# Queries and keys side by side in DRAM, and a limit on how far ahead heads are fetched

## The edit

Parts of queries and keys stand side by side in one DRAM tensor, so that a row of a head's query part and the row of the key part that belongs to it are 4 KB in one piece. One transfer then fills both operands of a matmul. All three layers use one assignment of parts to rows; in the causal layer each cut now writes 6 copies of parts instead of 5. The constant rows of a slot in the other layers are filled by one transfer, not two. A head's fetch is planned only once its number is less than the number of heads with planned maxima plus 6. The model's cost of a fetch on SyncE goes from 1.4 to 0.9 us, and to 2.0 us in layer 1. `operands` is new.

```diff
+AHEAD = 6
+Q_AT = (slice(1, 4), slice(0, 6, 5), slice(4, 5))
+K_AT = (slice(0, 5, 2), slice(1, 6, 4), slice(3, 4))
-    "store": (("DVE", 0.7), ("SP", 0.7)), "fetch": (("SP", 1.4), ("DMA", 3.0)),
+    "store": (("DVE", 0.7), ("SP", 0.7)), "fetch": (("SP", 0.9), ("DMA", 3.0)),
+    ("fetch", 1): (("SP", 2.0), ("DMA", 3.0)),
...
-        if u % H == 0 and ("qkv", L, u // H) not in ended:
+        if UNITS * L + u >= P.total.get("unit", 0) // 8 + AHEAD or u % H == 0 and ("qkv", L, u // H) not in ended:
             return False
...
-        QD = nc.dram_tensor("q_parts", (B, 6, 128, 1024), BF16, kind="Internal").ap()
-        KD = nc.dram_tensor("k_parts", (B, 6, 128, 1024), BF16, kind="Internal").ap()
-        RQD = nc.dram_tensor("rq_parts", (B, 5, 32, 1024), BF16, kind="Internal").ap()
+        QKD = nc.dram_tensor("qk_parts", (B, 6, 128, 2, 1024), BF16, kind="Internal").ap()
+        RQKD = nc.dram_tensor("rqk_parts", (B, 6, 32, 2, 1024), BF16, kind="Internal").ap()
...
+        def operands(L, u, k, r0, r1):
+            s, r = LAYERS[L].slot(u), 0
+            o = 2048 * s + 512 * k
+            if not LAYERS[L].causal:
+                o, r = 4096 + 1024 * (s // 2), 64 * (s % 2)
+            return RK[r + r0:r + r1, o:o + 1024].bitcast(BF16)
...
-                        for k, src in enumerate((QD[b, 0:3, rows, :], KD[b, 2:5, rows, :], QD[b, 2:5, rows, :], KD[b, 0:3, rows, :])):
-                            e.dma_start(slot(L, u, k, E0, 128), src).then_inc(slot_sem[t], 16)
-                        if h < ly.slots:
-                            for k, src in enumerate((RQD[b, 0:3], RKD[b, 2:5], RQD[b, 2:5], RKD[b, 0:3])):
-                                e.dma_start(slot(L, u, k, 0, 96), src).then_inc(slot_sem[t], 16)
+                        for k in (0, 2):
+                            m = slice(3 * k // 2, 3 * k // 2 + 3)
+                            e.dma_start(operands(L, u, k, E0, 128), QKD[b, m, rows].rearrange("m p o c -> m p (o c)")).then_inc(slot_sem[t], 16)
+                            if h < ly.slots:
+                                e.dma_start(operands(L, u, k, 0, 96), RQKD[b, m].rearrange("m p o c -> m p (o c)")).then_inc(slot_sem[t], 16)
                     else:
                         if u < ly.slots:
-                            e.dma_start(slot(L, u, 0, 48, M1), ins["fill1"][0:M1 - 48, :]).then_inc(slot_sem[t], 16)
-                            e.dma_start(slot(L, u, 1, 48, 64), ins["fill1"]).then_inc(slot_sem[t], 16)
-                        e.dma_start(slot(L, u, 0, 0, 48), QD[b, :, rows, :]).then_inc(slot_sem[t], 16)
-                        e.dma_start(slot(L, u, 1, 0, 48), KD[b, :, rows, :]).then_inc(slot_sem[t], 16)
+                            e.dma_start(operands(L, u, 0, 48, 64), ins["fill1"]).then_inc(slot_sem[t], 16)
+                        e.dma_start(operands(L, u, 0, 0, 48), QKD[b, :, rows].rearrange("m p o c -> m p (o c)")).then_inc(slot_sem[t], 16)
```

More of the change, by code:

```diff
@@ L84, in do @@
         t = after
-        for i, (engine, us) in enumerate(COST.get(kind, ())):
+        cost = COST.get((kind,) + a[0:1], COST.get(kind, ()))
+        for i, (engine, us) in enumerate(cost):
             t = max([t] + [self.free[k] for k, _ in banks if self.free[k] < LATER] if engine == "PE" else [t])
             t = self.spend(engine, t, us)
-            if engine != "PE" and (i == 0 or COST[kind][i - 1][0] == "PE"):
+            if engine != "PE" and (i == 0 or cost[i - 1][0] == "PE"):
                 for k, _ in banks:
@@ L140, in __init__ @@
                           for qh in range(2) if kt <= self.tiles_of[qh][-1]]
-            self.q_at, self.k_at = (slice(0, 3, 2), slice(1, 4, 2), slice(4, 5)), (slice(2, 4), slice(1, 5, 3), slice(0, 1))
             self.slots, self.scale = 6, 1.0 / float(np.sqrt(40.0))
@@ L145, in __init__ @@
             self.mains = [(kt, hh, qh, 0) for kt in range(8) for hh in (1, 0) for qh in range(2)]
-            self.q_at, self.k_at = (slice(3, 6), slice(0, 2), slice(2, 3)), (slice(1, 4), slice(0, 5, 4), slice(5, 6))
             self.slots, self.scale = 16, 1.0 / float(np.sqrt(8.0))
@@ L519, in fetch @@
             before = main_bank[before[0], lb.n2 * (before[1] // 2 + 1) - 1]
-        n = 2 + 2 * (u < ly.slots) if not ly.causal else (8 if u % H < ly.slots else 4) + (u < ly.slots)
+        n = (4 if u % H < ly.slots else 2) if ly.causal else 1
+        n += u < ly.slots
         P.do("fetch", L, u, before=before, total=P.count(("slot", ly.slot(u)), 16 * n),
@@ L733, in build @@
         REC = nc.dram_tensor("rates", (B, 16, 1024), F32, kind="Internal").ap()
-        RKD = nc.dram_tensor("rk_parts", (B, 5, 32, 1024), BF16, kind="Internal").ap()
         bank_full = [sem("bank_full%d" % k) for k in range(8)]
@@ L1787, in sync @@
                     if kind == "qk_parts":
-                        to = [((QD, KD)[which], 0, 128, (ly.q_at, ly.k_at)[which])]
+                        to = [(QKD, which, 0, 128)]
                         g.wait_ge(qk_cut, s.n)
                     else:
-                        to = [(RQD, 0, 32, ly.q_at), (RKD, 32, 32, ly.k_at)]
+                        to = [(RQKD, 0, 0, 32), (RQKD, 1, 32, 32)]
                         g.wait_ge(rope_cut, s.n)
                     for k, src in enumerate((sp[:, 0:512], sp[:, 512:1024], low)):
-                        for dd, r0, nr, at in to:
-                            o = dd[b, at[k], :, tc].rearrange("m p c -> p m c")
+                        for dd, qk, r0, nr in to:
+                            o = dd[b, (Q_AT, K_AT)[qk][k], :, qk, tc].rearrange("m p c -> p m c")
                             e.dma_start(o, src[r0:r0 + nr, :].unsqueeze(1).broadcast_to((nr, o.shape[1], 512))).then_inc(parts_sem[b][t], 16)
@@ L1911 @@
     fill = fill.reshape(8, 4096)
-    fill1 = _np.zeros((16, 1024), ml_dtypes.bfloat16)
-    fill1[13:16] = 1.0
+    fill1 = _np.zeros((16, 2048), ml_dtypes.bfloat16)
+    fill1[13:16, 1024:2048] = 1.0
     be = I["L0_ffn_b_expert"]
```

## What the kernel has to compute

```python
x = x + L0_attn(layernorm(x))   # a state-space scan, 16 states
x = x + L0_ffn(layernorm(x))    # attention of 16 heads, then a two-stage mixture of 8 experts
x = x + L1_attn(layernorm(x))   # causal attention, 16 heads, with shared rotary parts:
#   scores = q k^T + q_rope k_rope^T (32 rotary rows), / sqrt(8 + 32)
x = x + L1_ffn(layernorm(x))    # attention of 16 heads, then 8 experts, top one
```

## Baseline

| | before |
|---|---|
| time, median of 3 (lowest to highest) | 2741.87 us (2741.44 to 2743.07) |
| the profiled execution's own time | 2746.61 us |
| span of the profiled execution | 2744.8 us |
| mean granted TensorE clock | 0.951 |
| TensorE (PE) busy | 2339.9 us, 85% |
| VectorE (DVE) busy | 1856.2 us, 68% |
| ScalarE (ACT) busy | 1775.1 us, 65% |
| GpSimd (POOL) busy | 938.8 us, 34% |
| DMA moved | 202.80 MB in 151965 packets |

### One profiled run, no edit

The page is one execution under the profiler, slowest core; times in us unless marked ns, Lnnn a source line. Parts: engine busy times, 40 slices in busy tenths (PEclk is TensorE's granted clock), DMA queues, the critical chain, the costliest instruction groups (busy, mean ns, idle before and its releaser), DMA issues. The chain is left out here.

```text
span 2744.8 us, 44545 instructions
## 1 busy us (share of the span) xinstructions
PE 2339.9 (85%) x15879; PEld 907.7 (33%) x15958; DVE 1856.2 (68%) x3041; ACT 1775.1 (65%) x3759; POOL 938.8 (34%) x1573
## 2 busy tenths in 40 slices
PE   5789889888888999888889989978989988989934
PEld 3222223222322344444444444312223323423414
DVE  6779897878787575454555655678986787687410
ACT  4278777767766655545556556568877777777721
POOL 5450132453264266337415133014023222213222
PEclk8699999999999999999999999999999999999967
DMA  4331113112313312431322222112013213202304
GB/s 157 118 119 28 32 31 112 42 58 84 105 28 94 97 52 66 134 94 41 113 77 65 64 61 65 39 55 67 23 32 109 88 30 115 88 20 68 98 27 159
DMA packets 151965, 202.80 MB, mean 74 GB/s; under 512 B 23472, under 2 KB 104240, under 8 KB 151568
## 3 DMA queue, kind: packets, MB, share of 16 engines
q1 hardware_dynamic: 133344, 138.83, 16.8%
q0 software_dynamic: 17536, 59.58, 6.9%
q10 hardware_dynamic: 864, 1.53, 0.2%
HBM read 138.40 MB, written 57.93 MB: 72 GB/s over the span
## 5 line engine op out<-in xcount | busy, mean ns | idle before, releaser
L1240 ACT ACTIVATE PB<-bank 128x512 f32<-128x512 f32 (+3 forms) x2944 | 1440.1, 557 | 592.4 <-PE bank L946 308.2
L1420 DVE TENSOR_REDUCE small<-unit 128x1 f32<-128x1024 f32 x1024 | 1211.1, 1218 | 245.3 <-PE unit L966 235.5
L966 PE MATMUL unit<-RK 61*128 61x512 bf16 (+4 forms) x2764 | 871.9, 375 | 144.9 <-DVE small L1420 87.4
L1086 PE MATMUL bank<-PB,VP 128*32 128x512 f32 (+3 forms) x5888 | 760.8, 569 | 14.6 <-ACT PB L1240 7.9
L946 PE MATMUL bank<-RK 64*128 64x512 bf16 x2048 | 677.9, 387 | 72.8 <-ACT PB L1240 38.4
L1417 DVE CUSTOM_DVE_ANT_0 unit<-unit,maskb 128x640 f32<-128x640 f32 (+7 forms) x512 | 387.8, 770 | 325.3 <-PE unit L966 306.3
L966 PEld LDWEIGHTS unit<-RK 61*128 61x128 bf16 (+1 forms) x2816 | 211.6, 95 | 579.9 <-issue 254.2
L946 PEld LDWEIGHTS bank<-RK 64*128 64x128 bf16 x2048 | 154.4, 94 | 504.8 <-ACT PB L1240 327.5
L1655 POOL CAST small<-small 128x8 bf16<-128x8 f32 x192 | 36.7, 191 | 764.1 <-DVE small L1420 557.2
L942 PE MATMUL bank<-RK 128*128 128x512 bf16 (+2 forms) x959 | 279.0, 300 | 2.4 <-ACT PB L1240 0.9
L941 PE MATMUL bank<-RK 128*128 128x256 bf16 (+3 forms) x934 | 268.9, 299 | 12.4 <-ACT PB L1240 4.5
(11 more groups left out here) (183 smaller groups left out, 2044.1 us busy)
## 6 DMA issues: line engine op xcount, KB each, us to landing
RK<-q_parts SPq DMA_DIRECT2D x128, 96.0 KB
RK<-k_parts SPq DMA_DIRECT2D x128, 96.0 KB
RK<-rq_parts SPq DMA_DIRECT2D x48, 192.0 KB
RK<-rk_parts SPq DMA_DIRECT2D x48, 192.0 KB
q_parts<-SC SPq DMA_DIRECT2D x32, 256.0 KB, 2.8
k_parts<-SC SPq DMA_DIRECT2D x32, 256.0 KB, 2.8
XSB<-x_sorted SPq DMA_DIRECT2D x40, 192.0 KB, 4.1
y_sorted<-XSB SPq DMA_DIRECT2D x40, 192.0 KB, 2.1
```

The lines of the kernel that those rows point to most:

```text
L966: p = e.matmul(unit[k // 2 - 2][:, c0:c1], slot(L, u, 0, 0, rows)[:, 128 * qt:128 * qt + 128], slot(L, u, 1, 0, rows)[:, c0:c1], start=Tru ...
L1086: p = e.matmul(bank[k][32 * j:32 * j + 32, c0:512], VP[:, 8 * (pr // 8) + kt, 9 * h:9 * h + 32], prob(L, t)[:, c0:512], start=(kt == 0), s ...
L1240: e.activation(prob(L, t)[:, c0:512], bank[k][:, c0:512], ACT.Exp, scale=LAYERS[L].scale).then_inc(bank_free[k], 1)
L1420: e.tensor_reduce(m, unit[k // 2 - 2][:, :], AX.X, ALU.max, negate=True).then_inc(bank_free[k], 1)
```

## Timing with the edit

Change in run time: -0.72%.

| | before | after |
|---|---|---|
| time, median | 2741.7 us (2741.44 to 2743.07, 4 runs) | 2724.15 us (2723.08 to 2731.05, 4 runs) |
| ratio to before, 95% interval | | 0.9928 (0.991 to 0.9947) |
| the profiled execution's own time | 2746.61 us | 2731.05 us |
| its span, granted clock | 2744.8 us, 0.951 | 2729.3 us, 0.951 |
| TensorE, VectorE busy | 2339.9, 1856.2 us | 2339.8, 1854.0 us |

The kernel is 17.6 us faster. TensorE and VectorE do the same work in the same busy time; what went is waiting.

What follows compares the result with a forecast made beforehand. TensorE was taken to bound the middle layer, VectorE's row maxima and TensorE to share the limit in the others. 2741.9 - 13 (fetch stalls) - 2 (start) gave about 2727 us, range 2712 to 2746.

Steps and rivals of the forecast that it cites:

- main term: Middle layer: nine TensorE stalls on fetches each lose 1.4 to 2.4 us through halved transfers; about 17 us, counted as 13.
- rows of 4 KB should land no later than two of 2 KB: Middle-layer fetches: with bytes unchanged, the longer rows were to arrive at least as soon; no separate size given.
- The prediction's 17 us: Middle layer: nine stalls times 1.9 us, before one or two reappear as waits for other engines, leaving 13 us.
- The start, 2 us: Kernel start: the sixteen-fetch burst ends early, head 0 is whole about 1 us sooner; 2 us counted.
- That fetches run far ahead in the first and third layers: First and third layers: VectorE's row maxima and TensorE share the limit, fetches run far ahead; no gain counted there.
- The bounds of the layers: Middle layer placed between 737 and 1725 us, with TensorE busy 875.51 of 988 us and bounding it.
- The case against: All engines: changed costs and the limit of six reorder side work into matmul waits; about 2750 us; slower given 0.13.

## Review

### Why the prediction came out near, and where it was wrong

The prediction gave 2727 us, and 2724.15 us were measured. The total came out near by luck: its main term, 13 us, brought nothing that shows, its second, 2 us, isn't shown either, and a gain of about 16 us in two places that were not in its sum stood in for them.

**Main cause of the outcome.** The gain comes from the limit on how far ahead heads are fetched. SyncE issues all transfers in one order, and before the change bursts of up to sixteen fetches stood in it. At the start of the third layer eight fetches, 32 transfers, held it from 1786.23 to 1806.37 us. The sums that VectorE's reciprocal needs went out behind them; VectorE stood for 9.16 us and TensorE for 9.08 us, waiting for VectorE's maxima. With a limit of six heads ahead the fetches come one at a time. The stretch between the last pair of heads of the second layer and the first of the third fell from 33.0 to 20.7 us. With the transfers, the layout and the order of every other engine left as they were, and only SyncE's fetches held back, the kernel took 2725.8 us, ratio 0.9929 (0.9907 to 0.9951), as much as the whole change (0.9928); with only the third layer's fetches held back, 0.9942. With the new layout and without the limit it had 0.9963 (0.9952 to 0.9975): there the burst is shorter and VectorE's wait 3.8 us. With only the sums moved into the front of the burst it had 0.9967 (0.9949 to 0.9984) and VectorE's wait was gone; with only the shift rows moved forward, 1.0 (0.9979 to 1.0022). The sums were what was missed first; the shift rows stood in the same queue as the next limit, a wait of 5.5 us once the sums were moved. A further 4.2 us came in the first layer, between the last pair of the third sequence and the first of the fourth (26.4 us before, 22.1 after, and 22.1 also with only SyncE's fetches held back), where fetches also held SyncE for 14 us; VectorE's reciprocal waited 2.89 us for sums there, but which wait made the 4.2 us was not tested.

Point by point:

- *The main term, 13 us: each of nine stalls on fetches in the middle layer was to lose 1.4 to 2.4 us, because half the transfers are issued in half the time.* Wrong; this is the step that failed. The issues were halved as said, 9.9 to 4.9 us for a pair with rotary rows and 5.7 to 2.9 us for one without, but TensorE's waits for fetches went from 27.9 to 29.5 us in all (24.1 to 26.1 in the middle layer), and the middle layer gained nothing: 794.9 us before and 795.6 after from its first pair of heads to its last, in kernels that scatter by 5 us there. The failed link is "rows of 4 KB should land no later than two of 2 KB": what a wait lasts was set by the landing, not by the issuing. Each of the seven waits on rotary parts ends 13.4 to 13.9 us behind the pair's first issue before and 13.6 to 14.2 us after; behind the pair's last issue it is 3.9 to 4.4 us before and 8.8 to 9.5 us after. A transfer of 3 parts of 8 rows runs on three DMA engines (a DMA share of 0.18 to 0.19 of sixteen while little else moves), and the four of a pair take some 5 us there (an estimate, 393 KB at the 78 GB/s of that stretch). Before, with twice the transfers, a pair without rotary rows also ran at a share of 0.15 (1018 to 1022 us). With the 8 rows as outer dimension, the same bytes and the same number of transfers, the share rose to 0.49, times 16 about eight engines, the waits on rotary parts went from 19.5 us to none, and the kernel took 2702.12 us, ratio to before 0.9834 (0.9797 to 0.9872). No run shows why the 24-row transfers have three engines with 3 outside and eight with 8; only these two were measured for them. The prediction's 17 us were there to be had, but by another edit. The halved issuing is real, but it paid only where a burst was shortened.
- *The start, 2 us: with a shorter burst the first head is whole sooner.* Not shown. The two traces differ by 2.1 us at the first pair of heads, but SyncE's first fetch goes out at 72.83 us in place of 74.56, so 1.7 us of it are there before any fetch, and that start scatters from 72.80 to 75.11 us over the kernels traced here, with the new layout and without it. The kernel after with only the source of its rotary transfers rewritten, the same work up to there, issues that fetch at 75.11 us and has the first pair's output at 151.7 us, where before has it at 151.9. From the first fetch to that output it is 77.3 us before, 76.9 and 76.6 in these two: under 1 us. The burst did end early, at 82.8 us in place of 113.5.
- *That fetches run far ahead in the first and third layers*, taken as a reason to look no further there. That they run far ahead was the fault: not for the heads, which had their operands long before, but for what stood behind them in SyncE's queue. The row that said so was among those the prediction rests on: TensorE's wait for the maxima, 87.4 us in 131 times with one of 9.1 us. The prediction read it as a cost spread over the kernel and used only for the case against; the one of 9.1 us was not looked up. It went, and the total of that wait fell by 12.6 us, to 74.8.
- *The bounds of the layers.* The middle layer was taken as 737 to 1725 us. Its scores run from 971.6 to about 1790 us; the start of its first fetches had been read as its start, and so the gap behind it, at 1806 us, was taken for a part of the third layer.
- *The case against*, that the changed costs reorder the side work. The planned order, fetches left out, is the same in both kernels up to the start of the third layer. There the load of the missed sums is planned a little earlier, and 141 of 4014 steps change places. With the order of before kept and only SyncE's fetches held back, the stretch in question took 21.6 us, with the new order 20.7, and the whole kernel the same within the intervals: no loss from the reordering shows, and it is not what made the gain.

### What to carry to other kernels

A transfer that is issued early is not free: in a queue that keeps its order it delays whatever is planned behind it (here sums that were ready at 1790.4 us and went out at 1809.44), so look for a long run of issues and ask which small load or store stands after it and who waits for that. Look up the longest single wait of a group, not only its sum; one of 9 us among 131 marks a place, not a rate. Before a gain of 2 us is read from two traces, look at how far traces of the same work scatter. Before the number of transfers is cut, see how many DMA engines carry one (the DMA share while only it runs, times 16; here 0.18 gave three with 3 outside, 0.49 eight with 8), because its outer dimension may be what sets the landing.

### What the hardware showed that was not expected

- A 96 KB transfer with 3 as its outer dimension ran at 78 GB/s and a DMA share of 0.19, while stretches just before it, with transfers of 96 rows among them, reached 301 GB/s. With 8 outside, the same transfers ran at 148 GB/s and a share of 0.49, and changing the order of dimensions alone was worth 22 us of the kernel (2724.15 to 2702.12 us, ratios 0.9928 and 0.9834).
- Clock was lost around the 9 us standstill too. TensorE's granted clock was 0.98 from 1790 to 1806 us before, 0.63 from 1816 to 1823 us, right behind the standstill, and 1.00 in the same work of after (1785 to 1806 us); the first matmuls behind the standstill took 0.60 us where those ahead of it took 0.39. So nearly the same matmuls kept TensorE busy for 21.20 us in place of 17.96; by these two figures I estimate the clock's part in the 12.3 us at 3.2 us. By stretch, before and then after:

```profile
1790.00:1823.00 33.00, 21.20 (x138) 4.45 (x134) 20.77 (x18) 18.82 (x38) 1.55 (x8) 0.84 0.30 87
```
```profile
1785.00:1806.00 21.00, 17.96 (x136) 4.26 (x132) 20.06 (x18) 17.85 (x36) 4.11 (x10) 1.00 0.25 69
```
